# Keys turned once in fp32 and split behind the turn, three key slots, stores on SyncE, the shared expert first

### Which function is being tuned?

```python
B, N, C = x.shape                      # x: 4 x 256 x 256, 16 heads of 16
q = (x @ Wq + bq).reshape(1, B * N, H, hd)
kv = (cond @ Wkv + bkv).reshape(1, -1, 2, H, hd)      # cond: 6404 rows
k, v = (kv[:, :, 0], kv[:, :, 1])
...
q = _fq_sym(q, axis=-1)
k = _fq_sym(k, axis=-1)                # round(x / s) * s, s = max|x| / 127
v = _fq_sym(v, axis=2)
attn = jnp.einsum('bhqd,bhkd->bhqk', q, k)
attn = _fq_unsigned(jax.nn.softmax(attn, axis=-1), axis=-1)
out = jnp.einsum('bhqk,bhkd->bhqd', attn, v)
...
x = x + tanh(g_xattn) * (out @ Wp + bp)
# on layernorm(x): 64 experts of width 64, the best 8 per row by softmax of the
# router, and one shared expert behind a sigmoid gate
x = x + tanh(g_ffn) * (experts + sigmoid_gate * shared)
```

### What does the change do?

The quantised keys kq are turned as they are, in fp32: 8 turns a chunk and not 24. ScalarE copies the turned block from PSUM to `kt`; the split into three bf16 parts comes after that: ScalarE copies the high halves of `kt` into `turned`, GpSimd subtracts them (`kr`), ScalarE copies the high halves of `kr`, GpSimd subtracts again straight into `turned`. All stores of turned keys are issued by SyncE. kT has three slots, so heads 0 to 2 are loaded from `turned` and the later ones three heads ahead. The turn of the last chunk moves one score piece forward, ScalarE takes both last chunks before it rounds values. The order of the last head's weighted sums changes and the filler matmuls between the sums of the last two heads go. The shared expert becomes step 0, with its gate computed early and its weights in tiles of their own; 5 expert groups are loaded during the heads and 10 after the last exponential (before 7 and 8). Some tiles move in SBUF.

```diff
-NEAR = 2
-HELD = 2
+NEAR = 3
...
-ORDER15 = [1, 2, 3, 0]
+ORDER15 = [1, 3, 0, 2]
...
-EARLY, LATE = 7, 8
+EARLY, LATE, LAST = 5, 8, 2
...
+        def high(t, w):
+
+            return t[:, :, :].bitcast(BF16)[:, :, 1:2 * w:2]
+
+        def turned_done(engine, c):
+
+            engine.wait_ge(turned_taken, 2 * (c + 1))
+            engine.wait_ge(low_taken, c + 1)
...
+        def store(queue, c):
+
+            w = width(c)
+            turned_done(queue, c)
+            for g, rows in ((0, slice(NEAR * HD, P)), (1, slice(0, P))):
+                queue.dma_start(kT_d[g, rows, :, c * KC:c * KC + w], turned[rows, c % 2, :, g, 0:w]).then_inc(stored[c % 2], 16)
...
             def near(c):
                 if c == 0:
-                    sp.wait_ge(made, 4)
-                sp.wait_ge(turned_taken, c + 1)
+                    sp.wait_ge(made, 6)
+                turned_done(sp, c)
                 w = width(c)
                 for u in range(0 if c < NC - 1 else 1, NEAR):
                     sp.dma_start(kT[0:QR, u, c * KC:c * KC + w],
                                  turned[u * HD:(u + 1) * HD, c % 2, :, 0, 0:w]).then_inc(near_in[c % 2], 16)
 
             def load_head(u):
-                if u >= 2:
-                    sp.wait_ge(scored, NSC * (u - 1))
+                sp.wait_ge(scored, NSC * (u - NEAR + 1))
                 g, r = divmod(u * HD, P)
-                sp.dma_start(kT[0:QR, u % 2, :],
-                             kT_d[g, r:r + HD, :, :].rearrange("d t n -> (d t) n")).then_inc(heads_in[u % 2], 16)
+                sp.dma_start(kT[0:QR, u % NEAR, :],
+                             kT_d[g, r:r + HD, :, :].rearrange("d t n -> (d t) n")).then_inc(heads_in[u % NEAR], 16)
...
             for c in range(NC):
                 near(c)
+                store(sp, c)
                 if c == 7:
                     sp.wait_ge(q_stored, 16 * PARTS)
                     sp.wait_ge(made, 3)
                     sp.dma_start(qT[0:QR, :, :], qT_d.rearrange("g (h d) t n -> (d t) (g h) n", d=HD)).then_inc(q_loaded, 16)
             for b in range(2):
-                sp.wait_ge(stored[b], STORES * 16 * len(range(b, NC - HELD, 2)))
-            sp.wait_ge(scored, NSC)
-            at = (NC - HELD) * KC
-            sp.dma_start(kT[0:QR, 0, 0:at],
-                         kT_d[0, 2 * HD:3 * HD, :, 0:at].rearrange("d t n -> (d t) n")).then_inc(heads_in[0], 16)
-            for c in range(NC - HELD, NC):
-                sp.dma_start(kT[0:QR, 0, c * KC:c * KC + width(c)],
-                             turned[2 * HD:3 * HD, c % 2, :, 0, 0:width(c)]).then_inc(heads_in[0], 16)
-            for b in range(2):
                 sp.wait_ge(stored[b], STORES * 16 * len(range(b, NC, 2)))
-            for u in range(3, 5):
+            for u in range(NEAR, 6):
                 load_head(u)
             sp.wait_ge(v_unpacked, NC)
-            for u in range(5, H):
-                if u - 5 < EARLY:
-                    load_weights(u - 5)
+            for u in range(6, H):
+                if u - 6 < EARLY:
+                    load_weights(u - 6)
                 load_head(u)
             sp.wait_ge(exped15, WG)
+            sp.dma_start(w_shared[:, :, :], io["shared_gate_up"].rearrange("(k p) n -> p k n", p=P)).then_inc(shared_in, 16)
+            sp.dma_start(wd_shared[0:I, :], io["shared_down"]).then_inc(shared_in, 16)
             for g in range(NE, NW):
                 load_weights(g)
-            for g in range(NW, NG):
-                sp.wait_ge(added, g - NW + 1)
+            for g in range(NW, NEG):
+                sp.wait_ge(added, g - NW + 2)
                 load_weights(g)
...
             def split_keys(c):
 
-                b, n = c % 2, tiles(c) * D
-                if c == 0:
-                    pool.wait_ge(kq_first, 1)
-                else:
-                    pool.wait_ge(kq_ready, c)
-                pool.tensor_tensor(flat(kr1[:, b])[:, 0:n], flat(kq[:, b])[:, 0:n], split_view(kq, b)[:, 0:n],
-                                   ALU.subtract).then_inc(rest_ready, 1)
+                w = width(c)
+                pool.wait_ge(kt_taken, c + 1)
+                if c >= 1:
+                    pool.wait_ge(turned_taken, 2 * c)
+                    pool.wait_ge(low_taken, c)
+                pool.tensor_tensor(kr[:, :, 0:w], kt[:, :, 0:w], high(kt, w), ALU.subtract).then_inc(rest_ready, 1)
                 pool.wait_ge(rest_ready, c + 1)
-                pool.tensor_tensor(klo[b][:, :, :].rearrange("p i d -> p (i d)")[:, 0:n], flat(kr1[:, b])[:, 0:n], split_view(kr1, b)[:, 0:n],
-                                   ALU.subtract).then_inc(parts_ready, 1)
+                if c >= 2:
+                    pool.wait_ge(stored[c % 2], STORES * 16 * (c // 2))
+                    pool.wait_ge(near_in[c % 2], 16 * NEAR * (c // 2))
+                pool.tensor_tensor(turned[:, c % 2, PARTS - 1, :, 0:w], kr[:, :, 0:w], high(kr, w),
+                                   ALU.subtract).then_inc(low_taken, 1)
...
             split_low(0)
+            pool.memset(kT[:, 2, :].bitcast(U32), 0).then_inc(made, 1)
             split_low(1)
             split_low(2)
             for c in range(NC):
@@ -457,11 +463,9 @@
                     pool.wait_ge(k_first, 1)
                     keys = kq[:, 0].rearrange("p i (h e) -> p (i h) e", e=HD)
                     pool.tensor_tensor(keys, keys, last_axis(kscale_first[:, :], HD), ALU.mult).then_inc(kq_first, 1)
-                if c == 1:
-                    split_low(3)
+                if c + CTXS < NC:
+                    split_low(c + CTXS)
                 split_keys(c)
-                if 2 <= c < NC - 2:
-                    split_low(c + 2)
...
             def take_turned(c):
+
+                w = width(c)
                 act.wait_ge(turned_ready, c + 1)
+                if c >= 1:
+                    act.wait_ge(rest_ready, c)
+                    act.wait_ge(turned_taken, 2 * c)
+                nc.scalar.copy(kt[:, :, 0:w], pt[:, :, 0:w]).then_inc(kt_taken, 1)
                 if c >= 2:
                     act.wait_ge(stored[c % 2], STORES * 16 * (c // 2))
                     act.wait_ge(near_in[c % 2], 16 * NEAR * (c // 2))
-                w = width(c) // 2
-                nc.scalar.copy(turned[:, c % 2].bitcast(U32)[:, :, :, 0:w],
-                               pt[:, :, :, :].bitcast(U32)[:, :, :, 0:w]).then_inc(turned_taken, 1)
-
-            def store(c):
-                act.wait_ge(turned_taken, c + 1)
+                act.wait_ge(kt_taken, c + 1)
+                nc.scalar.copy(turned[:, c % 2, 0, :, 0:w], high(kt, w)).then_inc(turned_taken, 1)
+
+            def take_middle(c):
                 w = width(c)
-                for g, rows in ((0, slice(NEAR * HD, P)), (1, slice(0, P))):
-                    act.dma_start(kT_d[g, rows, :, c * KC:c * KC + w], turned[rows, c % 2, :, g, 0:w]).then_inc(stored[c % 2], 16)
+                act.wait_ge(rest_ready, c + 1)
+                nc.scalar.copy(turned[:, c % 2, 1, :, 0:w], high(kr, w)).then_inc(turned_taken, 1)
...
                 if 1 <= c < NC - 2:
                     take_turned(c if c > 1 else 0)
-                    store(c if c > 1 else 0)
-            take_turned(NC - 2)
-            store(NC - 2)
+                    take_middle(c if c > 1 else 0)
+            for c in (NC - 2, NC - 1):
+                take_turned(c)
+                take_middle(c)
 
             act.wait_ge(vsteps, 3)
             for n, (k, piece) in enumerate(((0, 0), (0, 3), (0, 1), (0, 2))):
-                if n == 1:
-                    take_turned(NC - 1)
-                    store(NC - 1)
...
             def turn_keys(c):
                 b = c % 2
-                pe.wait_ge(parts_ready, c + 1)
-                if c >= 1:
-                    pe.wait_ge(turned_taken, c)
-                parts = [split_view(kq, b), split_view(kr1, b), klo[b][:, :, :].rearrange("p i d -> p (i d)")]
+                if c == 0:
+                    pe.wait_ge(kq_first, 1)
+                    pe.wait_ge(bk_in, 32)
+                else:
+                    pe.wait_ge(kq_ready, c)
+                    pe.wait_ge(kt_taken, c)
                 for i in range(tiles(c)):
-                    for part in range(PARTS):
-                        for g in range(KD):
-                            mm = nc.tensor.transpose(pt[:, part, g, i * P:(i + 1) * P],
-                                                     parts[part][:, i * D + g * P:i * D + (g + 1) * P], identb[:, :])
+                    for g in range(KD):
+                        mm = nc.tensor.transpose(pt[:, g, i * P:(i + 1) * P], kq[:, b, i, g * P:(g + 1) * P], ident[:, :])
                 mm.then_inc(turned_ready, 1)
...
-                    pe.wait_ge(turned_taken, NC)
...
+                    pe.wait_ge(kt_taken, NC)
...
-                    pe.wait_ge(turned_taken, NC)
+                    turned_done(pe, NC - 1)
...
                     if c == 0 and u >= NEAR:
```

(125 more changed lines are left out.)

76 lines of the change are left out of this document (24 added, 52 removed).

### Where does the old version spend its time?

How to read it: one execution, slowest core, us unless ns; L and a number is a source line. 1 busy time by engine, 2 the same in 40 slices (tenths; PEclk the granted TensorE clock), 3 DMA queues, 4 the chain that set the end, 5 groups by cost and what they waited for, 6 DMA issues and landing times.

```text
span 305.3 us, 6186 instructions; the slowest of 8 cores (301.4 to 305.3 us)
## 1 busy us (share of the span) xinstructions
PE 264.6 (87%) x2471; PEld 202.0 (66%) x2471; DVE 257.2 (84%) x425; ACT 210.7 (69%) x202; POOL 211.1 (69%) x162
## 2 busy tenths in 40 slices
PE   1868899999999986768888888888888896999996
PEld 1757788888888873424555555555555796788884
DVE  2899979999899798989899999999999974676631
ACT  3360464443644546999989999999999874866642
POOL 9459574777677667789978888889978946242221
PEclk9999999999999999999799999999799998999999
DMA  5999454445574448637878877444540059950000
GB/s 145 302 349 254 98 126 106 105 103 116 119 130 104 105 103 160 94 62 187 184 143 203 207 189 183 84 84 82 83 81 2 2 155 302 328 173 2 0 2 19
DMA packets 22388, 40.28 MB, mean 132 GB/s; under 512 B 4035, under 2 KB 16822, under 8 KB 21686
## 3 DMA queue, kind: packets, MB, share of 16 engines
q1 hardware_dynamic: 12390, 31.06, 41.9%
q10 hardware_dynamic: 9968, 8.81, 12.7%
HBM read 29.65 MB, written 8.93 MB: 126 GB/s over the span
## 4 chain that ended last, share of the span: by engine, by line
PE 49%; DVE 30%; ACT 8%; POOL 6%; issue 3%; DMA 1%; ACTq 1%; SPq 1%; DVEq 0%; POOLq 0%
DVE s L1144 21%; POOL pT L506 6%; PE pt L777 5%; PE pacc L1007 5%; ACT e L630 3%; PE pk L86 3%; PE pv L86 3%; PE pv L87 3%; PE pv L88 3%; PE pk L87 3%; PE pk L88 3%; PE ps L845 2%; PE pgu L86 2%; PE pgu L88 2%; PE pgu L87 2%
## 5 line engine op out<-in xcount | busy, mean ns | idle before, releaser
L1144 DVE TENSOR_SCALAR_CACHE_REDUCE s<-ps 128x1024 f32<-128x1024 f32 (+2 forms) x112 | 117.6, 1107 | 4.8 <-PE ps L845 3.0
L506 POOL TENSOR_SCALAR pT<-words 128x2048 bf16<-128x2048 uint8 (+1 forms) x56 | 87.3, 1577 | 8.6 <-ACT words L637 4.3
L630 ACT ACTIVATE e<-s,bias,sq 128x6404 uint8<-128x6404 f32 x15 | 86.0, 5732 | 1.3 <-POOL bias L475 0.5
L845 PE MATMUL ps<-kT,qT 128*128 128x512 bf16 (+2 forms) x208 | 63.2, 383 | 18.0 <-DVE s L1144 12.3
L550 ACT ACTIVATE vT<-pv,bv 128x512 f32<-128x512 f32 (+1 forms) x25 | 15.7, 676 | 43.0 <-PE pv L88 43.0
L446 POOL TENSOR_TENSOR kr<-kq 128x1024 f32<-128x1024 f32 (+1 forms) x13 | 24.4, 1873 | 27.4 <-DVE kq L1095 27.3
L845 PEld LDWEIGHTS ps<-kT,qT 128*128 128x128 bf16 x208 | 13.9, 98 | 39.6 <-DVE s L1144 31.4
L86 PE MATMUL pk<-wkv_hi,ctx_hi 128*128 128x256 f32 x94 | 30.7, 327 | 3.8 <-DVE kint L1088 3.8
L890 PEld LDWEIGHTS po<-v,pT 128*128 128x128 bf16 (+1 forms) x832 | 26.8, 96 | 9.5 <-POOL pT L506 6.3
L534 POOL TENSOR_TENSOR act_in<-gu,share 128x256 f32<-128x256 f32 (+1 forms) x17 | 12.0, 712 | 29.3 <-DVE gu L1228 29.2
L873 PEld LDWEIGHTS pw<-ident,e 128*128 128x128 f32 x184 | 24.1, 148 | 11.2 <-issue 2.7
(11 more groups left out here) (196 smaller groups left out, 618.0 us busy)
## 6 DMA issues: line engine op xcount, KB each, us to landing
w<-in_experts SPq DMA_DIRECT2D x16, 768.0 KB, 7.9
kT<-kT_parts SPq DMA_DIRECT2D x13, 600.4 KB, 6.2
vT<-in_ctx SPq DMA_DIRECT2D x11, 512.0 KB, 10.2
kT_parts<-turned ACTq DMA_DIRECT2D x12, 384.0 KB, 7.2
kT_parts<-turned ACTq DMA_DIRECT2D x12, 288.0 KB, 5.6
kT<-turned SPq DMA_DIRECT2D x25, 48.0 KB, 4.7
kT<-kT_parts SPq DMA_DIRECT2D x1, 528.0 KB, 6.2
wkv<-in_Wkv SPq DMA_DIRECT2D x2, 256.0 KB, 5.0
```

The lines of the kernel that those rows point to most:

```text
L506: nc.gpsimd.tensor_scalar(*unpacking(u % 2, g), 1.0, 0.0, ALU.mult, ALU.add).then_inc(unpacked, 1)
L630: nc.scalar.activation(e8[:, u % 2, :], s[:, u % 2, :], ACT.Exp, bias=bias[:, u % 2:u % 2 + 1], scale=sq[:, u:u + 1], accum_out=sums[:, u: ...
L845: mm = nc.tensor.matmul(ps[:, piece_buffer(u, c), b - a:b - a + m], qT[:, u, :], kT[:, u % 2, b:b + m], start=True, stop=True)
L1144: nc.vector.tensor_scalar(s[:, j, a:a + w], ps[:, piece_buffer(u, c), 0:w], 1.0, None, ALU.mult, ALU.max, accum_out=smax[:, j, c:c + 1]).t ...
```

### How long did it take before?

| what | us |
|---|---|
| median of 3 runs | 306.13 (305.83 to 306.23) |
| the profiled execution, and its span on the slowest core | 307.1, 305.3 |
| busy: TensorE, VectorE, ScalarE, GpSimd | 264.6, 257.2, 210.7, 211.1 |
| GpSimd's subtraction kr<-kq (line 446), then klo<-kr (line 449), mean of one | 1.87, 2.15 |
| ScalarE's copy of a chunk's turned keys (line 559), mean of one | 1.40 |
| ScalarE's cast of 128x1024 fp32 (line 545), mean of one from 30 to 100 us | 1.05 |
| stores of turned keys, 384 KB and 288 KB, from issue to landing | 7.2, 5.6 |
| the near loads of 48 KB, from issue to landing | 4.7 |
| the chain on ScalarE from 112.56 to 123.91 us: two copies of turned keys; four store issues; the first rounding of values with the issue time behind it; three more roundings | 1.45 + 0.80; 2.70; 1.90; 4.30 |

### What was predicted before the run?

The prediction took TensorE to set the pace until about 112 us, then ScalarE alone to carry the chain to 123.91. Terms: -4.5 + 2.5 - 1.5 - 0.3 = -3.8 us, giving 302.3 us, between 299.0 and 306.0.

### What happened to the run time?

Run time went up by 1.7%.

The median of four executions is 311.86 us, against 306.17 of the kernel before on the same chip: a ratio of 1.0169 (95% 1.0110 to 1.0228), or 5.2 us more by the ratio. Every ratio here leaves out executions in which one die ran longer at a lower clock, so that of the changed kernel rests on two of its four. The profiled execution took 312.45 us.

What follows compares the result with a forecast made beforehand.

Steps and rivals of the forecast that it cites:

- The cycle: Each 512-key chunk, every 7.57 us: eight fp32 turns replace 24 bf16, 0.4 us counted for each of eleven turns, -4.5 us.
- The start of the attention: From 112.56 to 123.91 us: store issues go (2.7 us), but two chunks need copy, copy, subtraction, copy in series; +2.5 us.
- The tail and the shared expert: Last heads' weighted sums without fillers, capped by the last cast, -1.5 us; shared expert first fills a wait, -0.3 us.
- The way to the other side: Copies, GpSimd, near loads and stores exceed 7.57 us; ScalarE lags 0.3 us a chunk, attention 5 us later; 308 us; slower 0.14.
- fits into the cycle, barely: In each chunk: ScalarE's three copies, GpSimd's halves and the stores behind three near loads on SyncE were expected to fit 7.57 us.

### Why was the prediction wrong?

Forecast were 302.3 us, 1.3% faster; measured were 311.86, a ratio of 1.0169 to the kernel before. The main cause is the split of the keys behind the turn, with the order of GpSimd's and ScalarE's work that came with it: with the old key path put back and all else as changed the kernel took 0.9944 of the time before. The new path costs 6.9 us, and it costs them in two places. In the middle chunks GpSimd's subtractions now fall beside VectorE's chained operations and make them up to 3.6 times as long (0.68 us becomes 2.42); before the attention the series of copies and subtractions of the last two chunks holds up the rounding of the values. On the mean of the cores the last chunk comes 1.6 us later than with the old key path (113.3 and 111.7), and from there to the first exponential 5.1 us more pass (18.7 and 13.6). Leaving VectorE's half of the context split out, work and collision together, gave 3.2 us back, leaving out the split of the last two chunks 3.2 also, both together 5.1. About 1.8 us are not placed, and which of the split and the new order of GpSimd's work makes the collisions no run tells apart.

**The cycle, forecast -4.5 us: this step failed.** It counted 0.4 us for each of eleven turns made shorter on TensorE (which makes 4.4, not 4.5), and asked of the other engines only that their busy time fit. The price of the turn was about right: where TensorE didn't wait, its next operation began 0.88 to 0.95 us behind the first of the eight fp32 turns (forecast 0.88), and 1.32 behind the first of the 24 before. The gain was there where nothing else bound: chunks 8 to 11 took 28.2 us instead of 29.6, 0.35 a chunk. But in chunks 4 to 7 the step rose from 7.57 to 8.62 us, and in all the last chunk came 3.9 us later (113.3 against 109.4). In those chunks VectorE had been idle 0.59 us a chunk; that was its room, and its operations were taken to keep their lengths. They did not: the context split rose from 0.75 to 1.59 us a chunk and a product of the queries from 0.14 to 0.51. GpSimd's work had not grown. It had run right behind the quantised keys; now it waits for turn and copy, and so starts just as VectorE splits the next context (67.72 and 67.75 us on one core).

**The start of the attention, forecast +2.5 us for a series of copies and a subtraction in place of the store issues: held.** From the last chunk's keys to the first exponential it took 2.3 us longer (16.4 to 18.7). Both halves of the term were there: the stores taken from ScalarE save 2.8 (16.4 to 13.6 with the old key path), and the new key path costs 5.1 (13.6 to 18.7). That ScalarE also waits for a store's landing was not in the term; it took 0.73 to 1.00 us on four of eight cores. The half that cost was larger than the gain it was meant to serve.

**The tail and the shared expert, forecast -1.8 us together: half of it came.** Without the fillers the way from the last maximum to the output fell by 2.0 us (13.0 to 11.0), but the stretch behind it grew by 1.0 (49.3 to 50.3), 1.0 us net. That growth goes with TensorE's clock, core by core: over the 8 us behind the output six cores of the changed kernel show a mean granted clock of 0.79 and take 50.6 to 50.7 us from there to the end, two show 1.00 and take 49.3. With the last two chunks not split all eight cores show 1.00 and take 49.3, with the tail as changed. Before the change five of eight cores took 48.7, so of the 0.3 us forecast for the shared expert nothing is seen. No run put the fillers back, so whether their loss makes the clock fall stays open.

**The kernel's start, put at nothing in the sum: +2.8 us at the first chunk.** The memset of the third slot stood beside a chained VectorE operation, which took 2.09 us instead of 0.34. With the old key path and the memset kept, every chunk came 2.3 to 2.4 us later than before, to the last: there the start was paid in full. In the changed kernel the lateness falls to 1.2 us in chunk 3 before it grows again, so its share of the loss is open. With the memset moved the ratio was 1.0193, no better: GpSimd's next product, pushed back by the memset, met another chained operation of VectorE. No run took the memset off GpSimd.

**The way to the other side, 308 us by ScalarE falling behind: the right symptom with the wrong engine.** The cycle did exceed 7.57 us and the attention did start later, by 6.2 us (125.8 to 132.0). But ScalarE was not the engine that held the chunks: with its middle copy moved behind the next take of values the ratio was 1.0223, the step of chunks 4 to 7 was 8.56 us and the last chunk came at 113.2, as without the move (113.3). The 0.80 for faster rested on "fits into the cycle, barely"; a cycle with 0.6 us of room on VectorE deserved less.

### What carries over to other kernels?

When work of GpSimd is moved in time, look at which VectorE operations it will then stand beside, and whether these are on the chain: equal busy time is no promise of equal length. Count the room of the second busiest engine per cycle before taking work off the busiest; here VectorE had 0.6 us of room, its longer operations took 1.35, and a gain of 0.35 us a chunk became a loss of 1.05. What is put in series behind the last tile of a stage can be paid at the start of the next (18.7 us to the first exponential, 13.6 with the old key path), so try to keep it ahead of the bottleneck's last operation.

### What did the runs show of the hardware?

In these runs a collision of VectorE with GpSimd cost up to the rest of GpSimd's operation however small the operation that waits was: 0.34 us became 2.09 for 3 partitions by 256 beside a memset, 0.22 became 1.88 for a 128x64 scale beside a subtraction. Taking the one away exposed the next, with VectorE's context split left out and with the memset moved.

TensorE's granted clock fell on most cores where VectorE held TensorE up. The stretch from 50 to 60 us of core 6 (busy time and count of TensorE, its weight loads, VectorE, ScalarE and GpSimd, then granted clock, DMA share, GB/s), first in the changed kernel, with the wait that ends in it (timeline), then in the kernel before:

```profile
50.00:60.00 10.00, 7.39 (x38) 6.81 (x37) 8.29 (x9) 6.15 (x7) 8.55 (x5) 0.66 0.54 150
...
53.61 0.55 PE L85 MATMUL pk<-wkv_hi,ctx_hi 128*128 128x256 f32 x1 [2.61 <-DVE kint L1096]
```

```profile
50.00:60.00 10.00, 10.00 (x95) 9.02 (x92) 9.30 (x15) 5.98 (x8) 6.53 (x4) 1.00 0.37 87
```

TensorE was busy 7.39 of the 10 us and its clock stood on average at 0.66 of 2.4 GHz, that is, for most of the time at its lower level of 1.2; busy all of the time before it stood at 1.00. Seven of the eight cores of the changed kernel were below 1.00 in this stretch (0.66 to 0.83), none before. The eighth, core 1, waited 2.61 us for the same operation and stayed at 1.00, so the wait alone doesn't settle it.
